# A window-attention block with its MLP: one square in three on ScalarE, two MLP steps woven into attention's end, the last spreads issued by ScalarE, the norm folds behind the first scores

### What is the reference?

```python
def reference(x, ...):                       # x: (8, 128, 128, 32)
    a = shifted_window_attention(x, ...)     # windows of 4x4, 4 heads of 8
    x = x + layernorm(a, norm1_g, norm1_b)
    h = gelu(x @ fc1_w.T + fc1_b, approximate=False) @ fc2_w.T + fc2_b   # 32 -> 128 -> 32
    return x + layernorm(h, norm2_g, norm2_b)

def shifted_window_attention(x, ...):        # per window of N = 16 positions
    q, k, v = split_heads(window(roll(x)) @ qkv_w.T + qkv_b)
    q, k = q / max(norm(q), 1e-12), k / max(norm(k), 1e-12)
    attn = softmax((q @ k.T) * scale + bias)     # the mask is zero for these sizes
    return roll(unwindow((attn @ v) @ proj_w.T + proj_b))
```

### What does the change do?

On TensorE the scores of the first half go ahead of the folds that sum the squares, and on ScalarE the first row exponential goes ahead of the roots. In the MLP, ScalarE computes the square of every step `s` with `s % 3 == 2`; VectorE keeps the others, and the fold waits on two semaphores. Each of the four engine programs (loads, TensorE, ScalarE, VectorE) runs MLP turns 0 and 1 inside attention's turns 67 and 68; the PSUM banks of the MLP are dealt out anew, so that the first ones are those that attention leaves first, and eight instead of six input tiles lie outside the memory that attention uses. The DMA that spreads the roots is issued by ScalarE for the last eight steps (turns 66 to 73), with semaphores of their own, and by GpSimd for those before. Two small loads of the setup change places. The diff leaves out only the list of semaphore names.

```diff
@@ -43,7 +43,8 @@
 A_LAG = 4
 F_RING, X_RING = 18, 18
 WORK_SLOTS = 33
-X_FIRST = 6
+X_FIRST = 8
+MLP_AT = STEPS + 3
 GROUP = 6
 MLP_LAG = 12
 MLP_LEAD = 4
@@ -340,6 +341,8 @@
                 nc.tensor.matmul(qa_ps, wp[:, :], o_sum, start=True, stop=True).then_inc(S["a_ready"], 1)
             if on(t, 3):
                 values_of(t - 3, 0)
+            if on(t, 2):
+                scores_of(t - 2, 0)
             if on(t, 0) or on(t, A_LAG):
 
                 wait(eng, "ln_done", t)
@@ -355,8 +358,6 @@
                     mm = nc.tensor.matmul(st_ps[64:96, :], cst["c_fold_chan"], sq_a, start=True, stop=True,
                                           skip_group_check=True)
                 mm.then_inc(S["sums_ready"], 1)
-            if on(t, 2):
-                scores_of(t - 2, 0)
             if on(t, 3):
                 values_of(t - 3, 1)
             if on(t, 2):
@@ -406,6 +407,8 @@
                         v_sb[:, t % 3, :, J, :, :].rearrange("p a s c -> p s a c"),
                         v_ps[64 * J:64 * J + 64, :].rearrange("p (s a c) -> p s a c", a=2, c=N))
                 last.then_inc(S["v_copied"], 1)
+            if on(t, 2):
+                row_exp_of(t - 2, 0)
             if on(t, 0) or on(t, A_LAG):
 
                 rows = slice(0 if on(t, 0) else 64, 96 if on(t, A_LAG) else 64)
@@ -418,8 +421,6 @@
                 wait(eng, "ln_done", t + 1)
                 nc.scalar.activation(roots[rows, t % 2, :], roots[rows, t % 2, :], ACT.Exp, scale=-0.5, bias=undo_bias[rows, 0:1]
                                      ).then_inc(S["roots_ready"], 1)
-            if on(t, 2):
-                row_exp_of(t - 2, 0)
 
         def attn_dve(eng, t):
 
@@ -542,9 +543,15 @@
                 last.then_inc(S["q_placed"], 1)
 
         def h_pair(n):
-            return bank[:, 2 * ((n + 2) % 3):2 * ((n + 2) % 3) + 2, :]
-
-        f_bank, var_bank = bank[:, 6, :], bank[:, 7, 0:128]
+            return (bank[:, 4:6, :], bank[:, 1:3, :], bank[:, 6:8, :])[n % 3]
+
+        f_bank, var_bank = bank[:, 0, :], bank[:, 3, 0:128]
+
+        tail = STEPS + 2 - ROOT_LAG
+
+        def root_in(s):
+
+            return (f"r_in{s % 3}", 16 * (s // 3 + 1)) if s < tail else (f"rt_in{s % 3}", 16 * ((s - tail) // 3 + 1))
 
         def group_due(t):
 
@@ -582,9 +589,10 @@
                 for p in range(2):
                     if t == 0:
                         wait(eng, "p_ready", 2 * STEPS)
-                        wait(eng, "aev_done", STEPS)
+                        wait(eng, "kev_done", STEPS)
+                        wait(eng, "v_copied", STEPS)
                     if t == 1 and p == 0:
-                        wait(eng, "ln_done", STEPS + A_LAG)
+                        wait(eng, "on_ready", 2 * STEPS)
                     wait(eng, "gelu_done", 2 * t + p - 2)
                     for g in (2 * p, 2 * p + 1):
                         mm = nc.tensor.matmul(h_pair(2 * t + p)[:, g % 2, :], w1[32 * g:32 * g + 32, :],
@@ -594,7 +602,7 @@
             if 0 <= s < STEPS:
 
                 wait(eng, "gelu_done", 2 * (s + 1))
-                wait(eng, "on_ready", 2 * STEPS)
+                wait(eng, "aev_done", STEPS)
                 wait(eng, "f_copied", s)
                 for g in range(GROUPS):
                     mm = nc.tensor.matmul(f_bank[32 * g:32 * g + 32, :], w2[:, :], hid[:, 4 * (s % 2) + g, :],
@@ -604,7 +612,9 @@
             if 0 <= s < STEPS:
 
                 n = s % GROUP
-                wait(eng, "msq_ready", s + 1)
+                wait(eng, "ln_done", STEPS + A_LAG)
+                wait(eng, "msq_dve", s + 1 - (s + 1) // 3)
+                wait(eng, "msq_act", (s + 1) // 3)
                 wait(eng, "log_done", s // GROUP)
                 for j in range(4):
                     mm = nc.tensor.matmul(var_bank[32 * j:32 * j + 32, :], cst["c_fold"][:, 32 * n:32 * n + 32],
@@ -612,7 +622,19 @@
                                           skip_group_check=True)
                 mm.then_inc(S["fold_done"], 1)
 
+        def spread_roots(eng, t):
+            s = t - ROOT_LAG
+            if 0 <= s < STEPS:
+                m, n = s // GROUP, s % GROUP
+                wait(eng, f"root_out{m % 3}", 16 * (m // 3 + 1))
+                wait(eng, "mt_done", s - 2)
+                eng.dma_start(m_r[:, s % 3, :],
+                              root_dram[m % 3, GROUPS * n:GROUPS * n + GROUPS, :].unsqueeze(1).broadcast_to([GROUPS, C, COLS])
+                              ).then_inc(S[root_in(s)[0]], 16)
+
         def mlp_act(eng, t):
+            if t >= STEPS + 2:
+                spread_roots(eng, t)
             if t < STEPS:
                 for p in range(2):
                     wait(eng, "h_ready", 2 * t + p + 1)
@@ -620,6 +642,11 @@
                     first = 4 * (t % 2) + 2 * p
                     nc.scalar.activation(hid[:, first:first + 2, :], h_pair(2 * t + p), ACT.Gelu, bias=fc1_b[:, 0:1]
                                          ).then_inc(S["gelu_done"], 1)
+            s = t - 1
+            if 0 <= s < STEPS and s % 3 == 2:
+                wait(eng, "f_copied", s + 1)
+                wait(eng, "fold_done", s - 1)
+                nc.scalar.activation(m_sq[:, s % 2, :], m_f[:, s % F_RING, :], ACT.Square).then_inc(S["msq_act"], 1)
             m = group_due(t)
             if m is not None:
                 nc.scalar.preload_act_table_set("natural_log_exp_and_others")
@@ -635,13 +662,14 @@
                 wait(eng, "f_ready", s + 1)
                 nc.vector.tensor_scalar(m_f[:, s % F_RING, :], f_bank, fc2_b[:, 0:1], None, ALU.add
                                         ).then_inc(S["f_copied"], 1)
-                wait(eng, "f_copied", s + 1)
-                wait(eng, "fold_done", s - 1)
-                f = m_f[:, s % F_RING, :]
-                nc.vector.tensor_tensor(m_sq[:, s % 2, :], f, f, ALU.mult).then_inc(S["msq_ready"], 1)
+                if s % 3 < 2:
+                    wait(eng, "f_copied", s + 1)
+                    wait(eng, "fold_done", s - 1)
+                    f = m_f[:, s % F_RING, :]
+                    nc.vector.tensor_tensor(m_sq[:, s % 2, :], f, f, ALU.mult).then_inc(S["msq_dve"], 1)
             s = t - MLP_LAG
             if 0 <= s < STEPS:
-                wait(eng, f"r_in{s % 3}", 16 * (s // 3 + 1))
+                wait(eng, *root_in(s))
                 wait(eng, "my_done", s - 1)
                 nc.vector.scalar_tensor_tensor(m_t[:, s % 2, :], m_f[:, s % F_RING, :], chan[:, G2:G2 + 1],
                                                m_r[:, s % 3, :], ALU.mult, ALU.mult).then_inc(S["mt_done"], 1)
@@ -652,14 +680,8 @@
                 nc.vector.transpose(Y[:, s % 2, :], m_y[:, s % 2, :]).then_inc(S["y_ready"], 1)
 
         def mlp_pool(eng, t):
-            s = t - ROOT_LAG
-            if 0 <= s < STEPS:
-                m, n = s // GROUP, s % GROUP
-                wait(eng, f"root_out{m % 3}", 16 * (m // 3 + 1))
-                wait(eng, "mt_done", s - 2)
-                eng.dma_start(m_r[:, s % 3, :],
-                              root_dram[m % 3, GROUPS * n:GROUPS * n + GROUPS, :].unsqueeze(1).broadcast_to([GROUPS, C, COLS])
-                              ).then_inc(S[f"r_in{s % 3}"], 16)
+            if t < STEPS + 2:
+                spread_roots(eng, t)
             s = t - 2
             if 0 <= s < STEPS:
                 wait(eng, "h_ready", 2 * (s + 1))
@@ -686,8 +708,8 @@
                    (ls_in[:, :], inputs["L0_conv_logit_scale"].rearrange("h a b -> h (a b)")),
                    (fc1_b[:, :], inputs["L0_conv_fc1_b"].rearrange("(c o) -> c o", o=1))]
         vectors = [(chan_in[:, n:n + 1], a.rearrange("(c o) -> c o", o=1)) for n, a in enumerate(col_inputs) if n]
-        vectors += [(chan_in[16 * b:16 * b + 16, 0:1],
-                     inputs["L0_conv_qkv_b"][0:C].rearrange("(a b d o) -> b a d o", a=2, b=2, o=1)[b]) for b in range(2)]
+        vectors = [(chan_in[16 * b:16 * b + 16, 0:1],
+                     inputs["L0_conv_qkv_b"][0:C].rearrange("(a b d o) -> b a d o", a=2, b=2, o=1)[b]) for b in range(2)] + vectors
         table = [(cpb_w1[:, :], inputs["L0_conv_cpb_w1"].rearrange("k c -> c k")),
                  (cpb_b1[:, :], inputs["L0_conv_cpb_b1"].rearrange("(n k) -> k n", n=2))]
         table += [(cpb_w2[:, n, :], inputs["L0_conv_cpb_w2"].rearrange("h (n k) -> n k h", n=2)[n]) for n in range(2)]
@@ -713,11 +735,13 @@
                 sp.dma_start(bias_q[(h % 2) * N:(h % 2 + 1) * N, (h // 2) * N:(h // 2 + 1) * N],
                              bias_heads[h:h + 1, :].rearrange("o (q m) -> o q m", m=N)).then_inc(S["bias_in"], 16)
             for t in range(2, STEPS + LAST_LAG):
-                attn_loads(sp, t)
-                if t == STEPS + 1:
+                if t == STEPS:
                     for first in range(-MLP_LEAD, 0):
                         mlp_loads(sp, first)
-            for t in range(STEPS + MLP_LAG + 1):
+                if t >= MLP_AT:
+                    mlp_loads(sp, t - MLP_AT)
```

(14 more changed lines are left out.)

### What does the profiler show before the change?

The page is one execution under the profiler, slowest core; times in us unless marked ns, Lnnn a source line. Parts: engine busy times, 40 slices in busy tenths (PEclk is TensorE's granted clock), DMA queues, the critical chain, the costliest instruction groups (busy, mean ns, idle before and its releaser), DMA issues.

```text
span 1000.8 us, 30200 instructions
## 1 busy us (share of the span) xinstructions
PE 880.2 (88%) x11296; PEld 476.5 (48%) x11296; DVE 840.1 (84%) x1585; ACT 673.1 (67%) x1017; POOL 807.8 (81%) x969
## 2 busy tenths in 40 slices
PE   4689999999999999999999999999877988888840
PEld 3346566556556555655555565565542222222210
DVE  1568989989998998998999899989855589999985
ACT  0456776677677667767666776776655888888850
POOL 4558888888888888888888888888942279999996
PEclk9889999999999999999999999999997989999985
DMA  4425655655655655565556555556543458888865
GB/s 69 90 70 130 151 136 152 157 135 149 145 151 133 161 150 136 151 153 138 132 140 170 135 152 145 151 133 159 131 115 105 131 181 253 258 251 249 254 197 189
DMA packets 101896, 154.75 MB, mean 155 GB/s; under 512 B 30552, under 2 KB 31992, under 8 KB 101752
## 3 DMA queue, kind: packets, MB, share of 16 engines
q1 hardware_dynamic: 83796, 135.93, 51.1%
q0 software_dynamic: 17584, 16.90, 6.5%
q10 hardware_dynamic: 372, 0.00, 0.1%
HBM read 51.26 MB, written 34.28 MB: 85 GB/s over the span
## 4 chain that ended last, share of the span: by engine, by line
PE 42%; DVE 21%; issue 10%; DMA 10%; SPq 7%; ACT 4%; POOL 4%; ACTq 1%; POOLq 0%; DVEq 0%
PE bank L293 9%; DMA placed<-root_scratch 8%; PE bank L340 5%; PE bank L308 5%; SPq L255 4%; DVE work L503 4%; PE bank L319 3%; PE bank L324 3%; PE bank L330 3%; PE bank L590 3%; PE bank L282 3%; DVE work L499 3%; DVE work L445 3%; DVE rdenm L436 3%; POOL placed L539 2%
## 5 line engine op out<-in xcount | busy, mean ns | idle before, releaser
L539 POOL TENSOR_SCALAR placed<-work,const_sb 128x512 f32<-128x512 f32 x512 | 414.6, 827 | 1.5 <-DVE work L487 1.5
L308 PE MATMUL bank<-placed,km 128*32 128x128 f32 x4096 | 194.6, 274 | 0.0
L532 POOL TENSOR_SCALAR km<-work,rows_scale 128x512 f32<-128x512 f32 x128 | 102.3, 809 | 106.3 <-DVE work L484 106.3
L293 PE MATMUL bank<-placed,work 128*32 128x144 f32 x4096 | 164.7, 289 | 2.0 <-DVE work L445 1.5
L308 PEld LDWEIGHTS bank<-placed,km 128*32 128x32 f32 x4096 | 150.8, 109 | 19.3 <-issue 15.8
L621 ACT ACTIVATE placed<-bank,fc_b 128x1024 f32<-128x1024 f32 x128 | 134.4, 1112 | 31.5 <-PE bank L590 31.4
L293 PEld LDWEIGHTS bank<-placed,work 128*32 128x32 f32 x4096 | 125.3, 110 | 54.2 <-ACT work L391 46.5
L377 ACT ACTIVATE work<-work 128x512 f32<-128x512 f32 x64 | 40.4, 631 | 146.0 <-DVE work L462 146.0
L519 POOL TENSOR_TENSOR work<-work 128x256 f32<-128x256 f32 x128 | 94.5, 747 | 26.5 <-DVE work L456 26.5
L370 ACT ACTIVATE row_exp<-bank 128x512 bf16<-128x512 f32 x128 | 74.8, 585 | 53.7 <-PE bank L308 53.7
L445 DVE TENSOR_TENSOR work<-bank,rdenm 128x256 f32<-128x256 f32 x256 | 96.7, 419 | 4.4
(11 more groups left out here) (122 smaller groups left out, 1662.2 us busy)
## 6 DMA issues: line engine op xcount, KB each, us to landing
work<-roots SPq DMA_DIRECT2D x192, 256.0 KB, 4.6
work<-x SPq DMA_DIRECT2D x64, 256.0 KB, 3.1
placed<-v_sb SPq DMA_DIRECT2D x512, 32.0 KB, 2.0
x_scratch<-work SPq DMA_DIRECT2D x64, 256.0 KB, 2.3
placed<-root_scratch POOLq DMA_DIRECT2D x64, 256.0 KB, 6.4
y<-work SPq DMA_DIRECT2D x64, 256.0 KB, 4.9
work<-x_scratch SPq DMA_DIRECT2D x40, 256.0 KB, 5.3
m_x_first<-x_scratch SPq DMA_DIRECT2D x24, 256.0 KB, 5.1
```

The lines of the kernel that those rows point to most:

```text
L293: mm = nc.tensor.matmul(bank[32 * g:32 * g + 32, 6 + n // 2, (n % 2) * VW:(n % 2 + 1) * VW], P[:, half, n * 128 + g * 32:n * 128 + g * 32 ...
L308: mm = nc.tensor.matmul(s_ps[half][32 * jw:32 * jw + 32, cols(n)], km[:, s % 2, w, :, :].rearrange("p a m -> p (a m)"), qblk[:, s % 2, w, ...
L532: last = nc.gpsimd.tensor_scalar(km[:, s % 2, :, a, :], kn.rearrange("p (w m) -> p w m", m=N), rows_scale[:, a:a + 1], 1.0, ALU.mult, ALU. ...
L539: last = nc.gpsimd.tensor_scalar(qblk[:, s % 2, :, j * N:(j + 1) * N], qn.rearrange("p (w n) -> p w n", n=N), cst["c_mask_rows_ga"][:, j:j ...
```

### What were the times without the change?

| what | value |
|---|---|
| time, median of 3 runs | 1002.02 us (1001.6 to 1007.34) |
| profiled execution | 1002.62 us, span 1000.8 us |
| busy share of the span | PE 88%, DVE 84%, POOL 81%, ACT 67% |
| attention, 500 to 600 us: busy of 100 us | PE 97.67, DVE 90.86, POOL 87.45, ACT 70.91 |
| MLP, 850 to 900 us: busy of 50 us | DVE 49.08, POOL 47.84, PE 41.52, ACT 41.21; DMA share 0.86 |
| DVE copy L636 and transpose L652 in 800 to 900 us | 22.0 us in 31, 21.0 us in 30 |
| ACT gelu L621 and its table loads in 800 to 900 us | 66.3 us in 63; 11 loads of 1.28 us |
| POOL shift L667 in 800 to 900 us | 21.0 us in 19 and 12.1 us in 11 |
| PE scores of one half, L308, at 643.11 us | 1.11 us for 32 matmuls |
| last attention projection L340 ends / first gelu L621 starts | 757.99 / 764.18 us |
| last MLP matmuls L610 start / last transpose L652 ends | 967.49 / 998.34 us |

### What happened to the run time?

The edit cost 0.98% of the run time.

The changed kernel takes 1014.75 us (median, 1010.74 to 1017.63) against 1002.26 us before: ratio 1.0098, 95% interval 1.0061 to 1.0135. The kernel is slower by 1%, where 991 us were forecast. The profiled execution took 1014.34 us, span 1012.5 us.

What follows compares the result with a forecast made beforehand. VectorE was taken as the MLP's limit at 3.2 us a step, with GpSimd and the spread ring close behind; TensorE was 97% busy in attention. 1002 - 5 - 4 - 2 = 991 us, range 978 to 1004.

Steps and rivals of the forecast that it cites:

- the MLP's steady part: MLP steps before the drain: moving every third square off VectorE takes a step from 3.2 to about 3.1 us, -5 us.
- the drain: Last MLP products: eight spreads issued by ScalarE at once come at about 2.1 us, not 2.65, -4 us.
- the end of attention: Weaving puts the first gelu into ScalarE's wait for the last projection: one 2.3 us step less, part lost, -2 us.
- attention itself: Attention, folds behind 1.1 us of scores: TensorE's small gain against roots 1.1 us later, sum put at 0.
- spreads issued by ScalarE at once: Drain: without waiting behind GpSimd's sums, eight spreads should come at about 2.1 us each.
- 2.65: Drain before the change: three transfers in 14.9 us of chain, taken as about 2.65 us a step.
- VectorE's relief: MLP's steady part: VectorE, the limit at 3.2 us, loses 0.34 us of squares; the pace falls only to about 3.1.
- the ring of three spreads: MLP's steady part: the spread's three slots close in about 9.2 us, 3.1 us a step, close behind VectorE's 3.2.
- room for 0.2 us more: MLP's steady part: ScalarE gets 0.2 us a step more from the squares; the expected gain stayed 5 us.
- ScalarE waiting for VectorE's copy: MLP's steady part: ScalarE may stand waiting for VectorE's copy; no size given.
- The later roots: Attention: later roots push keys, GpSimd's placing and projection, 0.3 us in 64 steps, +19 against -11: 1010 us; slower 0.09.
- the 97% that I leaned on: Attention: TensorE, 97% busy, can win at most some 0.4 us a step, most of it already hidden.

### Why was the prediction wrong?

The forecast was 991 us, from 5 us less in the MLP's steady part, 4 us less in the drain, 2 us less at the end of attention and nothing in attention itself. The measured time is 1014.75 us against 1002.26 us. **The main cause is two parts of the change that each cost 4 to 8 us: the spreads that ScalarE issues, since they run on four DMA engines one behind the other, and the square on ScalarE, since it widens a gap in TensorE's work behind which TensorE's clock falls to half.** With both parts undone the kernel takes 1001.54 us (ratio 0.9972, 0.9942 to 1.0002); with the spreads alone undone 1010.33 us (1.0054), with the squares alone undone 1008.28 us (1.0048). So added to the kernel with neither, the spreads cost 0.76% and the square 0.82%; taken out of the changed kernel (1.0098) they give back 0.44% and 0.50%, and the intervals of about 0.3% leave open which is nearer. In the traces, VectorE's product of an MLP step serves as the mark.

**The drain: forecast -4 us, measured about +7.5 us.** The step that failed is that spreads issued by ScalarE at once would come every 2.1 us. I had read the long wait for a spread as GpSimd issuing late, behind its sums, and took the transfer itself as equal from either queue. The last twelve products take 38.7 us in place of 31.2. Neither pace of my sum stood in a row: the last eight products came every 2.5 us before, where I had counted 2.65, and every 3.3 us after. ScalarE's queue alone moved 99 GB/s on 26.5% of 16 engines, with 4 completion packets a transfer, and eight transfers ran one after the other at 3.2 to 3.4 us each. A spread reads four rows and writes each 32 times, so four is the size of its outermost extent. Cut into four transfers whose outermost extent is 32, with nothing else changed, the same twelve products took 28.4 us and the kernel 1006.22 us (1.0019, 0.9988 to 1.0049), with the loss through the square still in it. The idea of taking the issue off GpSimd was sound; the shape of the transfer undid it. The Trainium skill says this in "DMA: Bandwidth & Descriptors", under "Why a DMA increments its semaphore by 16 and not by 1" and "Rules for kernel authors": a DMA uses the largest number of engines up to 16 that divides the slowest extent of both patterns, from the hardware's queues always the lowest-numbered ones, from GpSimd's queue consecutive ones from a place that moves on. This case's traces agree: 4 completions a spread against 16 a store, and GpSimd's transfers overlap (7 to 8 packets in flight) where ScalarE's do not (4). By that rule the four-row spread could have been foreseen to run on four engines.

**The steady part: forecast -5 us, measured about +8 us** (0.82% of the kernel, of which 6.5 us lie between the products of steps 12 and 51: 129.7 us with the square on ScalarE, 123.2 us without, both with all spreads by GpSimd). Two steps failed.

First, that VectorE's relief is worth 0.1 us a turn. With all spreads by GpSimd and the third square computed by nobody the kernel takes 1002.74 us (0.9985), against 1001.54 us (0.9972) with all of them on VectorE: no gain. With all squares VectorE was busy 98% of the stretch from 840 to 940 us, but the ring of three spreads keeps the same pace: the product's wait for its spread grew from 1.6 us before to 8.8 us in 100, the spread's transfer made up 62% of the chain that ended last (before 42%), and the products stretched from 0.85 to 0.97 us. I had put the ring at 3.1 us a turn from the same rows and still counted 0.1 us of room, the difference of two numbers that the rows do not hold apart.

Second, that ScalarE has room for 0.2 us more. By busy time it does: 84 us in 100. But once in six turns it loads two tables (1.28 us each), and there TensorE has no slack. With the extra squares TensorE stands 1.2 us for the gelu behind the loads (with all squares on VectorE 0.6 us at the longest, between 840 and 940 us), and there or at most 2 us later its granted clock falls to 0.5, for 3.4 or 6.8 us. A group of six turns with such a stretch takes 20.4 us, one without 18.5 us. With two matmuls put into the gap, whose result nobody reads, the clock stayed at 1.00 between 815 and 960 us and the kernel fell from 1010.33 us (1.0054) to 1001.88 us (0.9977, 0.9950 to 1.0004). My prediction named no clock at all, though the page before shows it at full through attention and lower in places of the MLP. The Trainium skill's "TensorE: Matmul & The Clock Gate", "What's actually happening", says that the clock is held at half by default and that activity releases it. The trace has these two levels, 1.00 and 0.50, with 1.14 and 2.09 us for the same eight matmuls. Why the clock fell behind some gaps and not others stays open: in the kernel with the third square computed by nobody TensorE also stood up to 1.3 us for a gelu, was busy only 79.6 us in 100, and its clock stayed at 1.00 between 840 and 938 us.

I had named ScalarE waiting for VectorE's copy as the danger. The wait was there, 9.3 us in 100, but it was not the cause: with the square moved to where the copy is long done, and all spreads by GpSimd, the wait was gone and the time 1013.43 us (1.0085).

**The end of attention: forecast -2 us, and attention: forecast 0.** Both together measured -0.3% (0.9972, 0.9942 to 1.0002), which is not clear of noise. The first gelu started 8.8 us earlier, at 755.3 us; but three more table loads of 1.28 us stand between it and the next ones, and by turn 3 the gain is gone (772.6 against 772.5 us). The later roots, which I had named as the strongest way to a slower kernel (1010 us), did nothing: the residual of step 57 came 0.7 us later, where 0.3 us a step would have made it 17 us. TensorE's busy time in attention fell from 97.67 to 94.55 us in 100 at the same pace, so the 97% that I leaned on was not by itself the limit there; the three folds of a turn now start within 0.01 us of one another (at 641.45 us) and overlap. The time near my 1010 us came by none of the ways that I had named.

### What carries over to other kernels?

Before a transfer moves from one queue to another, look at the outermost extent of its pattern: the broadcast of four rows ran on four engines from ScalarE's queue, as its 4 completion packets showed (GpSimd's queue left 16 for the same rows), and whether the next one could overlap it depended on the queue. ScalarE, idle 16% of the time, had no room, since its idle time lay elsewhere than its burst: find the turn with the table loads and ask who stands behind it. And where work moves to an engine that feeds TensorE, count TensorE's gaps as well as its busy time: one gap of 1.2 us in 20 cost 1.9 us through the clock, and filling it with useless matmuls gave back the whole loss from the square. It did not make the square on ScalarE a gain: 1001.88 us with it (0.9977), 1001.54 us without (0.9972).

### What did the runs show of the hardware that I had not expected?

- Issued by ScalarE, a 256 KB spread of four rows takes 3.2 to 3.4 us and the next begins only behind it; issued by GpSimd the same spreads overlap; four transfers of 64 KB with 32 rows each land in 2.6 us, and the stores beside them in 2.6 us and not 5.3 us.
- TensorE's granted clock fell from 1.00 to 0.50 for 3.4 or 6.8 us, in a gap of 1.2 us or at most 2 us behind it, although TensorE was busy 85% of the time around it. With the gap filled it never fell between 815 and 960 us. Not every such gap was followed by a fall: of 32 groups of six turns with the square on ScalarE and the gap left open, 8 had none, and it was not tried which gaps are spared.
- A change of ScalarE's tables cost its load of 1.28 us and nothing behind it: the load at 879.53 us, the logarithm at 880.82 us.
- VectorE's product takes 0.74 us at the least and 2.08 us at the most in the changed kernel. The 25 products over 1 us overlap GpSimd's sums and shifts for 0.74 us on average, the 33 under 0.78 us for 0.31 us; that the overlap is the cause was not tried. With a third of the squares off VectorE the mean rose from 0.85 to 1.05 us, so part of what was taken from VectorE came back.
